# A two-layer decoder with routed experts on one core: streams in one piece, context products first, expert rows gathered by cards, the last four tiles added into the output

## The chip, the core and the metric

One core of a Trainium2 chip runs the whole program. It has five engines with a queue each: TensorE (PE; its weight loads are listed as PEld), VectorE (DVE), ScalarE (ACT), GpSimd (POOL) and SyncE (SP, which here only issues DMAs and reads registers). The engines run side by side and wait for each other through semaphores. The metric is the device time of one execution in microseconds, taken as the median of several runs.

## The reference

`x` is 16 x 256 x 256 in f32, the context 16 x 77 x 256. Six residual layers follow each other, each on a layer norm of x:

```
x = x + window_attention(norm(x))        # 16 heads, each token sees itself and the 8 tokens before
x = x + cross_attention(norm(x), ctx)    # 77 context rows, mask input (all ones)
x = x + ternary_ffn(norm(x))             # activations rounded to 8 bits by row, weights -1, 0, 1 packed in int32
x = x + linear_attention(norm(x))        # rope on q and k, elu + 1, running sums over the tokens
x = x + cross_attention(norm(x), ctx)    # causal in its first 77 rows
logits = norm(x) @ router_w.T            # 8 experts
probs = softmax(logits); weights, indices = top_k(probs, 2); weights /= weights.sum() + 1e-6
gate, up = split(norm(x) @ w13[e]); y_e = (silu(gate) * up) @ w2[e]
x = x + sum over the two chosen experts of weights * y_e
```

## The kernel before

The 16 batches run through four streams that are pipelined over the batches: A (window attention, lag 0), C0 (first cross attention and ternary layer, lag 1), L (linear attention, lag 2) and C1 (second cross attention and router, lag 3). Iteration `it` works on batch `it` in A, `it - 1` in C0, `it - 2` in L and `it - 3` in C1. Each stream has a head (layer norm, its transposes, for C0 and C1 the q projection too) and a body; the head of the next batch is issued in the iteration before. Every engine runs its share of each stream as a generator, one `yield` per step, and a string of letters per engine (`ORDER`, L1774) says in which order it takes the steps: a, b, c, d are the bodies of A, C0, L and C1, capitals the heads of the next batch. `run()` (L321) walks such a string, `iterate()` (L340) calls it for iterations -1 to 3 written out, for 4 to 14 in a hardware loop (`Fori`) and for 15 to 18 written out again. `FILL` (L1790) is the string for iterations -1 and 0, where x is a step of the context's keys and values for both cross attentions (`context()`); `DRAIN` (L1782) is that of iteration 18, where x is a step of the first expert tiles and p one of the late plan.

A stream's own steps depend on each other through semaphores (`after()`, L307). The head's reciprocal root (`rstd()`, L514, L319 to L530) runs on POOL, between VectorE's statistics (L1357, L1363) and ScalarE's normalisation (L639); PE then transposes (L921), ScalarE copies out of PSUM (L647), PE projects (L928, L936). C1's last steps are the router: logits on PE, `route()` on VectorE (L1580, some 38 small dependent operations for one batch), two rank products on PE (L1101, L1102), and on POOL four indirect DMAs (L575) that write the batch's normalised rows, each with token, gates and expert, twice into `sorted_rows`, sorted by expert.

The experts' work is 71 tiles (`NJ`) of 128 sorted rows. The plan (which expert, which first row) is made on VectorE. The first 52 tiles (`N_SURE`) are sure once batches 0 to 14 are routed; 8 (`N_DRAIN`) are interleaved with iteration 18, the rest run in a loop of two. For each tile ScalarE reads the first row's place into a register and loads 128 rows (L821, L822), PE transposes them (L1227) and multiplies (L1239, L1260), VectorE works out gate and target token (L1697, L1720), and POOL adds the result to `sum_scratch` in DRAM by an indirect DMA (L606) behind a tick (L604). Each such addition waits for the one before. Before the late tiles SP writes nine blocks of padding (L472, L474). When all 71 are added SP copies `sum_scratch` to the output in 16 DMAs (L488). SP also loads each batch's x (L406), context keys and values (L380 to L388, 14 DMAs a batch and stream) and the expert weights (L447, L448).

Of the kernel before, what the change touches and what calls it, by code (L numbers as in the profile page):

```python
# [14 lines left out]
P = 128  # L15
# [40 lines left out]
ROW = D + 4  # L56
C_TOK, C_G1, C_GD, C_E0 = D, D + 1, D + 2, D + 3
# [55 lines left out]
for _k, _w in TABLES.items():  # L113
# [9 lines left out]
_CROSS = {"kbd_in0": 64, "kbd_in1": 64, "v_in": 96, "q_ps": 1, "qT": 1, "s_ps": NUNIT,  # L123
# [9 lines left out]
    "C1": dict(_CROSS, mx=2, shift_p=2, r_ps=2, r_shift=1, r_exp=1, gates=1, pos=1, sorted=2 * TB * 16,  # L133
               stored=16, step=36),
# [5 lines left out]
def mega_kernel(nc, a, out):  # L140
    ctx = ExitStack()
    with ctx:
# [5 lines left out]
        hs_dram = nc.dram_tensor("sorted_rows", [E * CAP + P, ROW], F32).ap()  # L148
# [3 lines left out]
        build_layers(nc, ctx, a, acc_dram, v_dram, kT_dram, cv_dram, hs_dram, tab, table, next_row, out)  # L152


def build_layers(nc, held, a, acc_dram, v_dram, kT_dram, cv_dram, hs_dram, tab, table, next_row, out):

    with ExitStack() as ctx:
# [44 lines left out]
        tC1["h6"] = sb("h6_C1", [P, TB, ROW])  # L202
        tC1["posi"] = sb("posi_C1", [P, 2, TB], I32)
# [16 lines left out]

        hin = at_home("hin", [P, 2, ROW])
        hT = at_home("hT", [P, 2, KD, P])
        th = at_home("th", [P, 2, FF])
        inner = at_home("inner", [P, 2, FF])
        innerT = at_home("innerT", [P, 2, NC, P])
        y = at_home("y", [P, 2, D])
        pads = at_home("pads", [P, ROW])
        row_now = at_home("row_now", [1, E], I32)
        ticks = at_home("ticks", [P, 2])
# [4 lines left out]
        to = at_home("to", [P, 2], I32)  # L234
        mine = at_home("mine", [P, 2])
        gate = at_home("gate", [P, NJ])
        token = at_home("token_of", [P, NJ])
# [16 lines left out]
        mine_done, gate_sb = sem("mine_done"), sem("gate_sb")  # L254
        to_sb = sem("to_sb")
# [3 lines left out]
        PLAN_SURE, PLAN_LATE = 18, 18  # L259
        PAD_ROWS = 3 * P  # L260
        N_PADS = 2
# [59 lines left out]
        def run(eng, engine, stages, it, context, tiles, late):  # L321

            programs = {}
            if isinstance(it, int) and it in FILL:
                programs["x"] = context
# [7 lines left out]
            for turn in (FILL[it] if isinstance(it, int) and it in FILL else DRAIN if isinstance(it, int) and it == LAST else ORDER)[engine]:  # L333
                if turn in programs:
                    next(programs[turn])
            for turn, program in programs.items():
                if turn != "x" or it == max(FILL) or it == LAST:
                    assert next(program, "end") == "end", (engine, it, turn)

        def iterate(eng, engine, stages, context, tiles, late, between={}):  # L340

            for it in range(-1, max(LAG.values()) + 1):
                run(eng, engine, stages, it, context, tiles, late)
            with eng.Fori(max(LAG.values()) + 1, B - 1) as it:
                run(eng, engine, stages, it, context, tiles, late)
            for it in range(B - 1, B + max(LAG.values())):
                if it in between:
                    between[it]()
                run(eng, engine, stages, it, context, tiles, late)
# [5 lines left out]
        def _(sp):  # L355
# [8 lines left out]
            for q in (0, 1, 3, 2):  # L364
                sp.dma_start(w[:, 4 * q:4 * q + 4], a["proj"][:, 4 * q:4 * q + 4]).then_inc(w_in[q], 16)
                if q == 0:
                    for dst, src in (
# [1473 lines left out]
```

## Time and profile before

| | us |
|---|---|
| median of 3 runs | 1881.24 |
| lowest, highest | 1878.96, 1881.38 |
| the profiled execution | 1880.68 |
| its span | 1878.8 |
| PE busy | 1627.8 (87%) |
| VectorE, ScalarE, POOL busy | 1016.7, 771.9, 548.2 |

The span runs from the first to the last instruction that the profile shows. A row of a timeline gives start, duration, engine, line, operation and tiles, `xN` for N instructions joined, and in brackets how long the engine was idle before and what released it; "L1084" is line 1084 of the kernel before. PEclk is the mean granted TensorE clock, 1.00 being 2.4 GHz.

### The profile page before, as it was taken

How to read it: one execution, taken by the hardware profiler on the slowest of the kernel's cores; microseconds unless marked ns; L12 is line 12 of the kernel's file. 1: busy time of each engine (PE TensorE's matmuls, PEld its weight loads, DVE VectorE, ACT ScalarE, POOL GpSimd, SP SyncE). 2: the span in 40 equal slices, each digit the busy share in tenths (PEclk: the TensorE clock that was granted, in tenths of full speed). 3: DMA queues.
4: the chain of work that ended last, by engine and by line, in shares of the span. 5: the costliest groups of instructions: out<-in, count | busy, mean ns of one | idle time of the engine just before them, and what ended most of it. 6: DMA issues, size and time to landing. Idle time of an engine off the chain costs nothing. (4 is left out here: it accounts for less than half of the span.)

```text
span 1878.8 us, 32851 instructions
## 1 busy us (share of the span) xinstructions
PE 1627.8 (87%) x9842; PEld 1237.3 (66%) x9843; DVE 1016.7 (54%) x2911; ACT 771.9 (41%) x1786; POOL 548.2 (29%) x839
## 2 busy tenths in 40 slices
PE   3778898988989989889898898987869999999995
PEld 3656676866768768677686776855545556665563
DVE  1145576766767667685676866755354333333331
ACT  2334364463644636446265363533313233333331
POOL 2012224133242332422424324232112322222222
PEclk9878898999989999999899998988669999999998
DMA  5310111111101111011111111130061222222224
GB/s 172 81 34 17 20 22 23 27 31 29 22 21 29 27 29 22 21 40 16 29 22 26 35 15 30 26 147 21 8 224 35 51 42 45 44 43 42 45 45 109
DMA packets 201768, 82.96 MB, mean 44 GB/s; under 512 B 158212, under 2 KB 196596, under 8 KB 199924
## 3 DMA queue, kind: packets, MB, share of 16 engines
q1 hardware_dynamic: 173248, 49.96, 11.7%
q0 software_dynamic: 13296, 17.83, 5.5%
q10 hardware_dynamic: 15172, 14.50, 2.7%
q8 instruction: 28, 0.46, 0.1%
q14 instruction: 24, 0.20, 0.0%
HBM read 47.64 MB, written 38.80 MB: 46 GB/s over the span
## 5 line engine op out<-in xcount | busy, mean ns | idle before, releaser
L1239 PE MATMUL ps<-w_experts,hT 128*128 x568 | 263.4, 606 | 5.3 <-issue 2.6
L561 POOL TENSOR_TENSOR s_C<-s_C,small_C 128x616 f32<-128x616 f32 x64 | 84.7, 1324 | 413.1 <-DVE small_C L1438 413.1
L1239 PEld LDWEIGHTS ps<-w_experts,hT 128*128 128x128 f32 x568 | 103.2, 192 | 115.5 <-issue 115.3
L1710 DVE SCALAR_TENSOR_TENSOR th<-th,ps 128x512 f32<-128x512 f32 x71 | 48.8, 688 | 208.0 <-ACT th L839 208.0
L1036 PEld LDWEIGHTS ps<-vmain_C,pT_C 128*128 128x128 f32 x1024 | 132.8, 198 | 26.5 <-ACT pT_C L721 16.0
L1036 PE MATMUL ps<-vmain_C,pT_C 128*128 128x34 f32 x1024 | 136.3, 279 | 11.6 <-ACT pT_C L721 11.5
L1260 PE MATMUL ps<-w_experts,innerT 128*128 x568 | 136.1, 383 | 1.3 <-ACT innerT L853 0.8
L713 ACT ACTIVATE s_C<-s_C 128x512 f32<-128x512 f32 x128 | 80.9, 632 | 112.7 <-DVE s_C L1442 49.9
L606 POOL DMA_INDIRECT sum_scratch<-y,to x71 | 110.5, 1556 | 35.7 <-issue 35.7
L1260 PEld LDWEIGHTS ps<-w_experts,innerT 128*128 128x128 f32 x568 | 103.5, 192 | 13.6 <-issue 2.2
L1433 DVE TENSOR_TENSOR s_C<-ps,tab 128x616 f32<-128x616 f32 x32 | 25.6, 800 | 157.9 <-PE ps L1021 156.4
L921 PE MATMUL ps<-tab,h_C 128*128 128x128 f32 x192 | 42.7, 364 | 76.3 <-ACT h_C L639 76.3
L319 POOL TENSOR_TENSOR small_C<-tab 128x1 f32<-128x1 f32 x80 | 18.0, 225 | 305.7 <-DVE posi_C L1632 177.7
L928 PE MATMUL ps<-hT_C,w 128*128 128x256 f32 x256 | 96.0, 539 | 12.8 <-ACT hT_C L647 12.7
L1021 PE MATMUL ps<-kbd_C,qT_C 64*128 64x308 f32 x512 | 99.2, 476 | 7.6 <-DVE o_C L1455 3.1
L983 PE MATMUL ps<-pT_A,vw_A 128*128 128x96 f32 (+2 forms) x704 | 93.1, 294 | 9.2 <-DVE pT_A L1404 9.2
L604 POOL TENSOR_TENSOR ticks<-tab 128x1 f32<-128x1 f32 x71 | 13.1, 184 | 299.8 <-ACT y L846 294.3
L539 POOL TENSOR_TENSOR s_A<-s_A,small_A 128x1408 f32<-128x1408 f32 x16 | 41.0, 2562 | 197.3 <-DVE small_A L1400 197.3
L983 PEld LDWEIGHTS ps<-pT_A,vw_A 128*128 128x128 f32 x704 | 90.2, 209 | 12.7 <-issue 12.4
L720 ACT ACTIVATE pT_C<-ps 128x512 f32<-128x512 f32 x128 | 76.4, 597 | 47.8 <-PE ps L1030 47.5
L846 ACT ACTIVATE y<-ps,gate 128x256 f32<-128x256 f32 x71 | 33.7, 474 | 146.0 <-PE ps L1260 74.2
L928 PEld LDWEIGHTS ps<-hT_C,w 128*128 128x128 f32 x256 | 66.6, 274 | 35.0 <-ACT hT_C L647 22.9
(270 smaller groups left out, 3749.7 us busy)
## 6 DMA issues: line engine op xcount, KB each, us to landing
hin<-sorted_rows ACTq DMA_DIRECT2D x71, 130.0 KB, 2.1
w_experts<-in_w SPq DMA_DIRECT2D x8, 1024.0 KB, 10.5
vw_A<-v_scratch SPq DMA_DIRECT2D x256, 22.0 KB, 1.8
w<-in_proj SPq DMA_DIRECT2D x4, 1024.0 KB, 8.6
x_A<-in_x SPq DMA_DIRECT2D x16, 256.0 KB, 3.0
v_scratch<-v_A SPq DMA_DIRECT2D x16, 256.0 KB, 2.2
kbd_C<-keys_of_context SPq DMA_DIRECT2D x256, 9.6 KB, 1.6
sum_scratch<-x_out_C SPq DMA_DIRECT2D x16, 256.0 KB, 2.2
```

Of the source, the lines that this page charges most:

```text
L561: pool.tensor_tensor(t["s"][:, u % 2], t["s"][:, u % 2], mx.unsqueeze(2).broadcast_to([P, HH, SC]), ALU.subtract).then_inc(s["shift_p"], 1)
L606: pool.indirect_dma_start(acc_dram[0:rows, :], bass.IndirectOffsetOnAxis(ap=to[:, q:q + 1], axis=0), y[:, q], None, compute_op=ALU.add).th ...
L713: act.activation(pairs[:, :, 0:P], pairs[:, :, 0:P], ACT.Exp, scale=DH ** -0.5)
L720: act.activation(t["pT"][:, 0:NP4 * P], t["ps"][:, 0, :], ACT.Copy)
L921: last = pe.transpose(t["ps"][:, bank, kk * S + tile * P:kk * S + tile * P + P], src[:, tile, kk * P:(kk + 1) * P], ident)
L928: last = pe.matmul(t["ps"][:, bank, at:at + S], w[:, mat, k, half * P:(half + 1) * P], t["hT"][:, k, :], start=(k == 0), stop=(k == KD - 1))
L983: return pe.matmul(dst, t["vw"][:, j, half * P:(half + 1) * P], pT[:, j + 1 - n_j:j + 1, half, :, RADIUS:RADIUS + n_q], start=True, stop=True)
L1021: last = pe.matmul(t["ps"][:, g, 0:HG * SC], t["qT"][rows, half, tile * P:(tile + 1) * P], t["kbd"][rows, half], start=True, stop=True)
L1036: pe.matmul(o[:, r * 2 * DV:(r + 1) * 2 * DV], t["pT"][:, r * P:(r + 1) * P], t["vmain"][:, half * NP4 + r], start=(r == 0), stop=False, s ...
L1239: last = pe.matmul(gu[:, q, g], hT[:, q, k], w13(e, k, g), start=(k == 0), stop=(k == KD - 1))
L1260: last = pe.matmul(psY[:, q], innerT[:, q, c], w2(e, c), start=(c == 0), stop=(c == NC - 1))
L1710: dve.scalar_tensor_tensor(th[:, q], th[:, q], 1.0, gu[:, q, 0], ALU.add, ALU.mult).then_inc(gated_done, 1)
```

## The change

1. Setup. SP loads the weights' quarter 1 first, then the tables, then quarter 0; PE and ScalarE no longer wait for POOL's and VectorE's initial values before the context's keys and values. All seven first steps of these come ahead of A's own; the ternary weights are unpacked and transposed at the end of iteration 0 (letter i).
2. A, C0 and L run whole, head and body in the same iteration; only C1 keeps its head ahead (D). All order strings are new. C0's and C1's key and value loads are two steps.
3. `route()` leaves C1. C1 stores its normalised rows to `rows` in DRAM by SP and keeps its logits. Batches 0 to 11 are routed as one group in iterations 16 and 17 (letter r), batches 12 to 15 in iteration 18 (letter p). POOL scatters one card of 8 bytes (token, gate) per row and chosen expert, two indirect DMAs (L665) per step.
4. A tile's rows are gathered by POOL (L638) with the tokens on the tile's card, four tiles ahead. SP loads the cards of the 71 tiles one by one (L493 to L495): 40 before iteration 18, 31 at the end. ScalarE's loads and VectorE's gates and targets are gone. 40 tiles are sure (52 before), 14 are interleaved with iteration 18 (8 before).
5. The copy to the output waits for 67 tiles. The last four, of the sure ones, wait for the copy and add into the output itself.

The core of the diff:

```diff
+GROUPS = ((0, B - 4), (B - 4, B))
-N_SURE = ((2 * (B - 1) * S - E * (P - 1)) // P) // 2 * 2
+N_SURE = ((2 * GROUPS[0][1] * S - E * (P - 1)) // P) // 2 * 2
-N_DRAIN = 8
-N_EARLY = 8
+N_OUT = 4
+N_FIRST = N_SURE - N_OUT
+N_DRAIN = 14
+WHOLE = ("A", "C0", "L")
...
+        def whole(lane, n):
+            yield from lane(n, True)
+            yield from lane(n, False)
...
             for name, turn in zip(STREAMS, "abcd"):
-                for head in (False, True):
-                    n = it - LAG[name] + 1 if head else it - LAG[name]
-                    if not isinstance(it, int) or 0 <= n < B:
-                        programs[turn.upper() if head else turn] = stages[name](n, head)
+                n = it - LAG[name]
+                if not isinstance(it, int) or 0 <= n < B:
+                    programs[turn] = whole(stages[name], n) if name in WHOLE else stages[name](n, False)
+                if name not in WHOLE and (not isinstance(it, int) or 0 <= n + 1 < B):
+                    programs[turn.upper()] = stages[name](n + 1, True)
...
         def _(sp):
+            load_proj(1)
...
+            load_proj(0)
...
             def context():
+                load_all(1)
+                load_proj(3)
+                load_proj(2)
+                sp.wait_ge(init_pool, N_POOL)
...
+                        after(sp, t, "norm", n, 2)
+                        sp.dma_start(rows_dram[bass.ds(n * S, S), :].rearrange("(t p) c -> p t c", p=P), t["h6"][:, :, :]) \
+                          .then_inc(t["sem"]["rows_out"], 16)
...
+            def load_cards(i):
+                for lo, hi in (((0, N_FIRST), (NJ - N_OUT, NJ)), ((N_FIRST, NJ - N_OUT),))[i]:
+                    with sp.Fori(lo, hi) as j:
+                        row = sp.value_load(plan[0:1, 1, bass.ds(j, 1)], min_val=0, max_val=E * CAP)
+                        sp.dma_start(cards[:, bass.ds(j, 1)].rearrange("p o c -> p (o c)"), cards_dram[bass.ds(row, P), :]) \
+                          .then_inc(cards_in[i], 16)
...
             def other_weights():
+                sp.wait_ge(plan_step, PLAN_SURE)
+                sp.wait_ge(carded, 16 * N_CARDS[0])
+                load_cards(0)
                 for e in range(E // 2):
                     announce(e)
...
-            sp.wait_ge(added, 16 * NJ)
+            sp.wait_ge(added, 16 * (NJ - N_OUT))
             for b in range(B):
                 sp.dma_start(out[b], acc_dram[b * S:(b + 1) * S, :]).then_inc(out_stored, 16)
             sp.wait_ge(out_stored, 16 * B)
+            sp.wait_ge(added, 16 * NJ)
...
         def _(pool):
-                        for e in range(2):
-                            for tile in range(TB):
-                                pool.indirect_dma_start(
-                                    hs_dram[:, :], bass.IndirectOffsetOnAxis(ap=t["posi"][:, e, tile:tile + 1], axis=0),
-                                    t["h6"][:, tile, :], None).then_inc(s["sorted"], 16)
...
+            def gather(j, q):
+                if j < N_FIRST or j >= NJ - N_OUT:
+                    pool.wait_ge(cards_in[0], 16 * N_SURE)
+                else:
+                    pool.wait_ge(cards_in[1], 16 * N_LATE)
+                if j >= 2:
+                    pool.wait_ge(hT_ps, j - 1)
+                rows = GROUPS[0][1] * S if j < N_FIRST or j >= NJ - N_OUT else B * S + P
+                pool.indirect_dma_start(hin[:, q], None, rows_dram[0:rows, :],
+                                        bass.IndirectOffsetOnAxis(ap=cards[:, j, 0:1], axis=0)).then_inc(h_in[q], 16)
...
             def scatter(j, q):
+                if j == NJ - N_OUT:
+                    pool.wait_ge(out_stored, 16 * B)
...
+            def scatter_cards(i):
+                n = N_CARDS[i] // 2
+                pool.wait_ge(placed, i + 1)
+                for tile in range(n):
+                    for k in range(2):
+                        pool.indirect_dma_start(cards_dram[:, :], bass.IndirectOffsetOnAxis(ap=card_at[:, k, tile:tile + 1], axis=0),
+                                                card[:, tile, k, :], None).then_inc(carded, 16)
+                    yield
...
 ORDER = {
-    "Pool": "bdddbccbadbdDBCA",
+    "Pool": "dbcdadbcbcbadbD",
-    "TensorE": "dbabdccdbadbdcbdadbadbadbcdcadbcdbdbdbcbbcddaccadccabbDDBCBA",
+    "TensorE": "dbdcbcbdacbaadbadbcdbabdacdcbabdcdbcdbdbcdbdbcbcdacdcabbaDD",
...
 DRAIN = {
-    "Pool": "dddxdxxxdxxxx",
+    "Pool": "dxdxdxxxxxxxdxxxxxxxxxxxxxxxxxxxxxppppppppxx",
```

PE at the end of a loop turn, before: L936 with oT_L and oT_A are the output products of L and A, L1077 and L1084 the ternary layer of C0, `h_C` and `hT_C` the heads of C1 and then C0.

```order
L921 MATMUL ps<-tab,o_L 128x128 x4
L936 MATMUL ps<-w,oT_L 128x256 x4
L936 MATMUL ps<-w,oT_A 128x256 x4
L311 ISA
L1077 MATMUL ps<-identb,hq_C 128x128 x4
L1084 MATMUL ps<-ternT,hTb_C 128x256 x4
L921 MATMUL ps<-tab,h_C 128x128 x4
L928 MATMUL ps<-hT_C,w 128x256 x4
L921 MATMUL ps<-tab,h_C 128x128 x4
```

PE there after (L1155 and L1162 are the ternary layer, L1014 the output product, L999 and L1006 a head, L1100 the scores of a cross attention):

```order
L1155 MATMUL ps<-identb,hq_C 128x128 x4
L1162 MATMUL ps<-ternT,hTb_C 128x256 x4
L1014 MATMUL ps<-w,oT_A 128x256 x4
L999 MATMUL ps<-tab,h_C 128x128 x4
L1006 MATMUL ps<-hT_C,w 128x256 x4
L359 REGISTER_ALU
L359 COMPARE_AND_BRANCH
L1100 MATMUL ps<-kbd_C,qT_C 128x308 x2
L999 MATMUL ps<-tab,h_C 128x128 x4
L1100 MATMUL ps<-kbd_C,qT_C 128x308 x2
L999 MATMUL ps<-tab,h_L 128x128 x4
```

A's output product moved behind the ternary products, C0's and L's heads moved into the next turn, between C1's score products, and C1's second norm stands in that turn too.

POOL around the router's scatters in the loop, before (`small_C` is the head's rstd chain):

```order
L319 TENSOR_TENSOR small_C<-tab 128x1
L575 DMA sorted_rows<-h_C,posi_C 33920x260 x4
L319 TENSOR_TENSOR small_C<-tab 128x1
L523 TENSOR_SCALAR small_C<-small_C 128x2
L525 TENSOR_SCALAR small_C<-small_C 128x2
L527 TENSOR_TENSOR small_C<-small_C,tab 128x2
L530 TENSOR_TENSOR small_C<-small_C 128x2
```

POOL in iteration 17, after: L665 scatters cards, L606 is C1's shift of its scores, L621 L's rotation; below, L597 adds the bias and L638 gathers a tile's rows.

```order
L606 TENSOR_TENSOR s_C<-s_C,small_C 128x616
L665 DMA sorted_cards<-card,card_at 33920x2 x2
L621 TENSOR_TENSOR rotA_L<-rotA_L,rotB_L 128x512
L665 DMA sorted_cards<-card,card_at 33920x2 x2
L621 TENSOR_TENSOR rotA_L<-rotA_L,rotB_L 128x512
L665 DMA sorted_cards<-card,card_at 33920x2 x16
```

And at the start of iteration 18 (L647 and L656 are the tick and the addition of tile 0):

```order
L597 TENSOR_TENSOR x_out_L<-x_out_L,bo 128x512
L638 DMA hin<-rows,cards 128x256
L606 TENSOR_TENSOR s_C<-s_C,small_C 128x616
L638 DMA hin<-rows,cards 128x256
L606 TENSOR_TENSOR s_C<-s_C,small_C 128x616
L638 DMA hin<-rows,cards 128x256 x3
L647 TENSOR_TENSOR ticks<-tab 128x1
L656 DMA sum_scratch<-y,cards 3072x256
```

The scatters left the loop; 48 small ones stand in iterations 16 and 17, and the last C1's shifts stand behind the first gathers.

SP in iteration 18, before, from the last of the expert weights to the padding (L472 and L474):

```order
L447 DMA w_experts<-in_w 128x2048
L448 DMA w_experts<-in_w 128x1024
L472 TENSOR_LOAD row_now
L472 ISA x2
L474 ISA
L474 DMA sorted_rows<-pads 128x3x260
```

And after, from C1's last context load on, where L493 to L495 are a loop over 36 cards (a second one of four follows, and then the second half of the expert weights):

```order
L410 DMA vtail_C<-values_of_context 26x2x16 x4
L493 UNCONDITIONAL_BRANCH
L493 ISA
L494 TENSOR_LOAD plan
L494 ISA x2
L495 ISA
L495 DMA cards<-sorted_cards 128x2
L493 REGISTER_ALU
L493 COMPARE_AND_BRANCH
```

The card loads came in ahead of the second half of the expert weights.

## Rows read from the trace of the kernel before

**Rows 1.** Windows: stretch, length, busy PE, PEld, DVE, ACT, POOL, PEclk, DMA, GB/s.

```profile
299.20:1151.90 852.70, 761.81 (x5588) 628.14 (x5588) 590.75 (x1662) 423.65 (x1012) 285.13 (x462) 0.95 0.14 26
1151.90:1234.20 82.30, 74.09 (x508) 61.76 (x508) 53.56 (x153) 38.45 (x92) 25.91 (x43) 0.88 0.15 27
1234.20:1310.90 76.70, 58.22 (x384) 43.26 (x384) 44.82 (x141) 30.42 (x73) 24.14 (x42) 0.84 0.27 99
1310.90:1407.20 96.30, 67.96 (x335) 49.54 (x335) 42.14 (x135) 26.54 (x62) 18.57 (x28) 0.66 0.33 113
1407.20:1474.20 67.00, 59.89 (x230) 37.51 (x229) 29.21 (x122) 19.20 (x42) 16.40 (x22) 0.90 0.20 40
1474.20:1856.40 382.20, 377.02 (x1394) 229.36 (x1392) 121.41 (x375) 123.23 (x254) 111.08 (x128) 1.00 0.27 43
```

**Rows 2.** Timeline of all engines, start (start, duration, engine, operation, idle and releaser).

```profile
13.35 0.23 DVE L1313 CAST identb<-tab 128x128 bf16<-128x128 f32 x1 [13.35 <-DMA qT_C<-in_mask]
...
17.94 0.58 PE L912 MATMUL ps<-identb,s_C 64*128 64x64 bf16 x8 [17.94 <-DVE s_C L1331]
...
29.53 1.09 PE L921 MATMUL ps<-tab,h_A 128*128 128x128 f32 x4 [11.01 <-ACT h_A L639]
```

**Rows 3.** Timeline of PE in iteration 0.

```profile
40.76 1.89 PE L928 MATMUL ps<-hT_A,w 128*128 128x256 f32 x8
...
78.08 4.90 PE L983 MATMUL ps<-pT_A,vw_A 128*128 128x32 f32 x22 [9.20 <-DVE pT_A L1404]
```

**Rows 4.** Timeline of PE in one turn of the loop, at its two ends.

```profile
691.53 1.09 PE L921 MATMUL ps<-tab,h_C 128*128 128x128 f32 x4 [4.41 <-ACT h_C L639]
693.31 3.50 PE L928 MATMUL ps<-hT_C,w 128*128 128x256 f32 x8 [0.69 <-ACT hT_C L647]
...
756.98 0.36 PE L1101 MATMUL ps<-small_C,tab 128*128 128x16 f32 x2
...
763.20 0.61 PE L1084 MATMUL ps<-ternT,hTb_C 128*128 128x256 bf16 x4 [0.52 <-DVE hTb_C L1503]
```

**Rows 5.** Windows table, same columns, in the same turn of the loop.

```profile
690.00:691.00 1.00, 0.00 (x0) 0.00 (x0) 0.96 (x7) 0.70 (x2) 0.78 (x5) 0.50 0.30 61
...
696.50:763.90 67.40, 63.97 (x498) 52.91 (x496) 49.31 (x134) 34.87 (x85) 18.06 (x21) 1.00 0.11 20
```

**Rows 6.** Timeline of POOL at the end of that turn.

```profile
764.20 0.96 POOL L575 DMA_INDIRECT sorted_rows<-h_C,posi_C  x1 [0.31 <-issue]
...
766.75 0.20 POOL L530 TENSOR_TENSOR small_C<-small_C 128x2 f32<-128x2 f32 x1
```

**Rows 7.** View of one line, the router's scatters: duration, idle before, landing.

```profile
L575 POOL DMA_INDIRECT sorted_rows<-h_C,posi_C x64: 956/966/1244, 295.3 to 1458.9; - x64
...
  issue: 17.6, 64
...
DMA to landing us min/median/max: 2.4/2.6/7.0
```

**Rows 8.** Timeline of PE, the first expert tile.

```profile
1407.16 0.69 PE L1227 MATMUL ps<-tab,hin 128*128 128x128 f32 x2
```

**Rows 9.** Timeline of SP, the end of C1's last context loads.

```profile
1362.64 3.64 SPq L388 DMA_DIRECT2D vtail_C<-values_of_context  x4
```

**Rows 10.** Timeline of SP, the padding, in a short and a long window.

```profile
1384.69 3.09 SPq L474 DMA_DIRECT2D sorted_rows<-pads  x3
...
1384.69 15.48 SPq L474 DMA_DIRECT2D sorted_rows<-pads  x9
```

**Rows 11.** Timeline of all engines, end.

```profile
1854.37 1.99 PE L1260 MATMUL ps<-w_experts,innerT 128*128 x8 [0.79 <-ACT innerT L853]
...
1858.32 0.18 POOL L604 TENSOR_TENSOR ticks<-tab 128x1 f32<-128x1 f32 x1 [2.16 <-DMA sum_scratch<-y,to]
1858.96 1.55 POOL L606 DMA_INDIRECT sum_scratch<-y,to  x1 [0.46 <-issue]
1862.72 10.43 SPq L488 DMA_DIRECT2D out<-sum_scratch  x16
```

More of the change, by code:

```diff
@@ L319, in carry, with run @@
             eng.tensor_tensor(t["small"][:, col:col + 1], table("row"), table("row"), ALU.add)
-        def run(eng, engine, stages, it, context, tiles, late):
+        def whole(lane, n):
+            yield from lane(n, True)
+            yield from lane(n, False)
+        def run(eng, engine, stages, it, setup, context, route, tiles, late):
             programs = {}
             if isinstance(it, int) and it in FILL:
-                programs["x"] = context
+                programs["i"], programs["x"] = setup, context
+            if isinstance(it, int) and it in ROUTE:
+                programs["r"] = route
             if isinstance(it, int) and it == LAST:
@@ L348, in iterate @@
                     between[it]()
-                run(eng, engine, stages, it, context, tiles, late)
+                run(eng, engine, stages, it, setup, context, route, tiles, late)
         programs = ctx.enter_context(ExitStack())
@@ L618, in none @@
                 yield
-            iterate(pool, "Pool", {"A": stage_A, "C0": stage_cross(tC0, 0), "L": stage_L, "C1": stage_cross(tC1, 1)}, context(), tiles(), none())
+            iterate(pool, "Pool", {"A": stage_A, "C0": stage_cross(tC0, 0), "L": stage_L, "C1": stage_cross(tC1, 1)}, none(), context(), route(), tiles(), late())
             after(pool, tC1, "stored", B, 0)
-            with pool.Fori(0, (NJ - 1 - N_DRAIN) // 2) as i:
-                scatter(2 * i + N_DRAIN, 0)
-                scatter(2 * i + N_DRAIN + 1, 1)
-            scatter(NJ - 1, 0)
+            after(pool, tC1, "rows_out", B, 0)
+            for j in range(N_DRAIN, NJ):
+                if j + 4 < NJ:
+                    gather(j + 4, j % 2)
+                scatter(j, j % 2)
         @block.scalar
@@ L1276, in tiles, with route_part, route, late @@
                     yield
-            def none():
-                return
-                yield
-            iterate(pe, "TensorE", {"A": stage_A, "C0": stage_cross(tC0, 0), "L": stage_L, "C1": stage_cross(tC1, 1)}, context(),
-                    tiles(), none())
+            def route_part(i, bank):
+                n = NT if i == 0 else TB * (GROUPS[i][1] - GROUPS[i][0])
+                pe.wait_ge(gates, i + 1)
+                picked = chosen[:, 0:n].rearrange("p t e -> p (t e)")
+                pe.matmul(bank[:, 0:n * E], table("before"), picked, start=True, stop=True)
+                pe.matmul(bank[:, NT * E:(NT + n) * E], table("ones"), picked, start=True, stop=True).then_inc(route_ps, 1)
+                yield
+            def route():
+                after(pe, tA, "x_out", B, 0)
+                yield from route_part(0, tA["ps"][:, 0])
+            def late():
+                after(pe, tC1, "logits", B, 0)
+                yield from route_part(1, tC1["ps"][:, 0])
+            iterate(pe, "TensorE", {"A": stage_A, "C0": stage_cross(tC0, 0), "L": stage_L, "C1": stage_cross(tC1, 1)}, setup(), context(),
+                    route(), tiles(), late())
             def step(j, q):
@@ L1753, in late @@
                 assert done[0] == PLAN_SURE + PLAN_LATE, done
-            iterate(dve, "VectorE", {"A": stage_A, "C0": stage_cross(tC0, 0), "L": stage_L, "C1": stage_cross(tC1, 1)}, context(),
-                    tiles(), late())
+            iterate(dve, "VectorE", {"A": stage_A, "C0": stage_cross(tC0, 0), "L": stage_L, "C1": stage_cross(tC1, 1)}, setup(), context(),
+                    route(), tiles(), late())
             def step(j, q):
```

501 lines of the change are left out of this document (263 added, 238 removed).

## The prediction

> **What bounds the kernel now.** I read the table of stages first [rows 1]. TensorE (PE) is the engine to follow: in the eleven rolled iterations (299.2 to 1151.9, 77.5 us each) it is busy 69.3 us of each, and in the last 63 expert tiles 377.0 of 382.2, 6.07 us a tile. The stages between are thinner: 1234.2 to 1310.9 (iteration 16, up to C0's last batch) has 58.2 of 76.7, and 1310.9 to 1407.2 has 68.0 of 96.3 at a mean granted clock of 0.66. The last 22.4 us of the span have no PE at all [rows 11]. So a gain can come from five places: the start, the idle time of each iteration, the two thin stages and the tail. The timelines say what ends the waits there.
>
> At the start PE waits until 29.53 for ScalarE's normalised x, though the constants that the setup needs are there at 13.35 [rows 2]. The context's keys and values then stand between A's own products: A's first q/k product starts at 40.76 and the windows' wait of 9.2 us, on VectorE's softmax, ends at 78.08 [rows 3].
>
> In the loop all waits of a size stand at the wrap. After the ternary products (L1084) PE idles 4.41 us for C1's normalised h_C and 0.69 for its copy, and the eight L928 products behind take 3.50 us [rows 4]. The granted clock is 0.50 at 690.0, that is 1.2 instead of 2.4 GHz, after PE was idle from 687.1, while the other 67.4 us of the iteration run at 1.00 [rows 5]. h_C is late through POOL: the four row scatters of the router stand ahead of the head's rstd chain, the last at 764.20, and the chain ends at 766.95 [rows 6]. Those scatters wait for VectorE's routing chain.
>
> **The steady iteration.** One iteration from wrap to wrap is 77.4 us: 68.85 busy, 8.55 idle. The stretch of half clock, 6.9 us, holds about 4.3 busy, of which 2.15 is lost. Work at full clock is therefore 66.7, and the router's rank products (L1101 at 0.36 [rows 4], and as many of L1102 overlapping it) take some 0.4 of it: 66.3 stays. The new order puts A's output product behind C0's ternary one, and C1's head behind that. Walking PE along it with the waits that the same pairs have now, I find 0.5 to 0.9 at each of five handovers (the 0.52 ahead of L1084 and the 0.69 behind a copy are the patterns [rows 4]) and about 0.75 for C1's second head, which queues on POOL behind A's probabilities: 3.9 in all. I keep 2 us for a half clock after the thin stretch at the wrap. Sum 66.3 + 3.9 + 2 = 72.2. Bounds: 70.2 if the clock never falls, 77.4 if the order's own waits take the place of the one that goes. The 38 small VectorE operations of the old chain lie beside PE and are worth nothing by themselves. What they give is that nothing of the router stands ahead of the next head on POOL. Iterations 4 to 15 are twelve: 12 x 5.2 = 62. The twelfth takes 82.3 now [rows 1]; I take it like the others, which is 5 more.
>
> **The start.** The context's products wait for the first weights and constants alone, near 13.4, the constants' arrival now [rows 2]. The seven steps that now fill the time up to 40.76 are done before h_A arrives, near 24. A's first q/k product comes at 25.3 instead of 40.76: -15.5. The softmax wait stays. Setting up the ternary weights at the end of iteration 0 costs some 2.8 (0.58 of products [rows 2] and two handovers). The pipelined filling keeps -12 to -18, as the first iterations lose the interleaved heads' waits too; I take -18 for the end of A(3), 281 for 299.2. Bounds -12 and -22. So A(15) ends near 281 + 12 x 72.2 = 1147, against 1234.2: -87.
>
> **Iteration 16 and 17.** The group's routing (24 tiles in one chain of some 38 VectorE steps) lies beside other work. But POOL now issues 48 card scatters. One indirect DMA costs 0.97 and 0.27 of issue [rows 7], so each turn "r" (two) 2.5 us, and several stand ahead of rstd chains of C1 and C0: +4 to 5 there. Against it the iteration loses its own wrap wait. I take 70 for 76.7, so C0(15) ends at 1217 (before 1310.9). Call that moment T; there the lead is largest, 94.
>
> From T on the change costs. Before, the first expert tile starts 96.3 after T, held up by little but L's and C1's own work [rows 1, 8]. After, the first gather needs the 40 sure cards in SBUF, and SP loads these one by one. SP comes to them after C1's last context loads. Now these end at 1362.64 + 3.64, T + 55.4 [rows 9]; with the iteration some 5 longer by POOL's scatters, T + 60.5. The price of one card, a register load and a DMA whose address it gives, is that of the pad stores: 3.09 us for the first three, 15.48 for nine [rows 10], so 1.03 to 1.72. In a loop its turn comes on top, which no row shows. I take 1.5, nearer the first three, since the nine fall into a stage with a third of the DMA engines' time in use [rows 1] and the cards come before those weights: 40 x 1.5 = 60. Bounds 40 x 1.03 = 41 and 40 x 2.1 = 84. Then a gather of 1.24, 2.6 to its landing [rows 7] and a handover: first tile at T + 126, for T + 96.3. C1(15) can't fill this: its shift on POOL is queued behind gather 0, so DVE and PE of C1(15) wait with it. PE idles 50 to 60 us here.
>
> The price of a card is where the Trainium skill speaks against the change: "DMA: Bandwidth & Descriptors", section "Latency and other measured facts", gives a register load (tensor_load) a floor of about 600 ns. The trace's first three pad stores hold one each and take 1.03 altogether [rows 10], so it need not be more than the 1.5 above; if it came on top of 1.2 for issue and turn, a card would be 1.8, and the estimate with that page's figure is 12 us later for the whole.
>
> **The tiles.** 71 x 6.07 = 431. Before, 67.0 went by for the first 8 tiles [rows 1], 18.4 more than 8 x 6.07, for C1's rest. That stays, and as C1 was held up, some 6 more. ScalarE's loads and VectorE's gates go, but neither bounds the tile: PE does. POOL has per tile a gather (1.24), a tick (0.64 with its issue) and a scatter (1.55) [rows 11], under 4 of 6.07. The late routing costs: 16 card scatters (16 x 1.24 = 20) stand in POOL's queue ahead of scatter 13, and the y buffers cover about 8 of it: +12, bounds 4 and 20. Sum from the first tile: 431 + 18.4 + 6 + 12 = 467. PE ends at T + 126 + 467 = T + 593 = 1810; before, T + 545.5 = 1856.4. So 47 of the lead of 94 are given back.
>
> **The tail.** PE ends at 1856.36, the last scatter's tick waits for the scatter before until 1858.32, and the copy is issued at 1862.72 and fills the rest, 15.9 to the end of the span [rows 11]: 22.4. After, the copy starts once the fifth scatter from the end has landed, four tiles earlier, near PE's end - 15.6, and ends about at PE's end. Then four scatters one behind the other. The distance of tick and copy (1858.32 to 1862.72) says 4.4 for one: 17 after PE's end instead of 22.4, so -5. If the scatters started with the tiles it would be -16; if the copy is slowed by gathers and scatters, 0.
>
> **Sum.** 1810 + 17 = span 1827. The profiled run is 1880.68 against a span of 1878.8 and a median of 1881.24, so 1.9 to 2.4 lies outside: **1829 us**, -2.8%.
>
> **Rivals.**
> - No half clock at the wrap: 70.2 an iteration, 12 x 2 = 24 less, 1805. For it: PE's idle stretches would be under 1 us each, and the granted clock falls now after one of over 4 [rows 4, 5]. Against: several in a row make a thin stretch.
> - Cards at 2.1 each, as in the dearer pad stores with a loop's turn: 24 more, 1853.
> - Slower. Streams in one piece put each head behind its own batch's predecessor: C0's and L's heads need A's and C0's last output, which the old order had an iteration ahead. If that wait (residual, statistics, rstd on POOL, normalisation, two products: the 4.41 of now) returns at the wrap, the iteration stays at 77.4 and the 12 x 5.2 = 62 go, while cards and late routing still cost 47: 1829 + 62 = 1891. It decides from 76.5 us an iteration on (52 / 12 = 4.3 above mine). Against it: between A's output and C0's head stand C1's score products.
> - The change doesn't do what it says at the end: the copy runs no earlier, since it waits for SP's last cards or the scatters lag: +5, 1834, within the forecast's own range.
>
> **Chances.** Forecast's case, 1813 to 1843: 0.5. No half clock: 0.2. Dear cards: 0.16. Slower: 0.11. Within 0.2%, 3.8 us, about what a measurement can tell: 0.03. The range reaches from the second case with the cards at their lower bound (1805 - 19, about 1785) to 1878, short of the slower case. Faster 0.86, same 0.03, slower 0.11.
>
> **What would show it.** Right: PE's first context product near 13.4; an iteration of 70 to 74 with no wait over 2 us at the wrap; a gap of PE near T + 60 to T + 126 in which SP issues 40 card loads, 1.5 us apart; the copy of the output beside the last four tiles, and four scatters 4.4 apart behind it. Wrong: an iteration over 76, cards outside 1.0 to 2.1 us, a tile period above 6.1, or a start that is late by DMA (the constants behind the weights).

## The result, and the profile after

The changed kernel takes 1820.08 us (median of four runs, 1816.97 to 1822.94) against 1880.65 for the kernel before, also over four: a ratio of 0.968, interval 0.966 to 0.970. Forecast were 1829 us and a range of 1785 to 1878. The profiled execution has a span of 1816.9; the sum of the prediction was a span of 1827. The 10 us between are small only because larger misses of both signs cancel. The windows, cut at A's last outputs of batches 3 and 15, at C0's last output and at the first tiles, with the columns of [rows 1]:

```profile
278.50:1109.60 831.10, 789.73 (x6048) 644.76 (x6048) 615.38 (x1381) 465.40 (x1093) 254.61 (x445) 1.00 0.14 25
1109.60:1199.10 89.50, 64.52 (x380) 48.69 (x380) 50.11 (x147) 28.66 (x69) 32.86 (x44) 0.77 0.25 81
...
1199.10:1265.00 65.90, 45.83 (x272) 32.01 (x272) 31.48 (x84) 20.79 (x48) 42.36 (x55) 0.73 0.06 11
1265.00:1332.90 67.90, 8.98 (x26) 5.20 (x26) 3.19 (x4) 4.50 (x11) 5.77 (x5) 0.50 0.16 45
```

Twelve iterations take 831.1, 69.26 each, at a granted clock of 1.00; before, eleven took 852.7 at 0.95, 77.5 each [rows 1]. Iteration 16 takes 89.5, for 76.7 before. In the last window PE is busy 9.0 of 67.9. In the table T is C0's last output, as in the prediction.

| stretch of the span | before | forecast | after | after less forecast |
|---|---|---|---|---|
| start, to A's fourth output | 299.2 | 281 | 278.5 | -2.5 |
| twelve iterations | 935.0 | 866 | 831.1 | -35 |
| to C0's last output (T) | 76.7 | 70 | 89.5 | +19.5 |
| to the first tile | 96.3 | 126 | 133.8 | +8 |
| first tile to the end | 471.6 | 484 | 484.0 | 0 |

The start, PE's timeline (answers to [rows 2, 3]):

```profile
13.70 6.19 PE L1280 MATMUL ps<-at_L,w 128*128 128x308 f32 x16 [13.70 <-DMA qT_C<-in_mask]
...
26.22 1.97 PE L1006 MATMUL ps<-hT_A,w 128*128 128x256 f32 x8 [1.59 <-ACT hT_A L722]
...
63.61 4.90 PE L1062 MATMUL ps<-pT_A,vw_A 128*128 128x32 f32 x22 [9.20 <-DVE pT_A L1497]
```

The context's products start with the constants, A's first q/k product comes 14.5 us earlier than at 40.76, and the softmax wait stays at 9.20. The end of a turn of the loop, PE's timeline (answers to [rows 4]), and the window of one whole turn:

```profile
690.85 0.61 PE L1162 MATMUL ps<-ternT,hTb_C 128*128 128x256 bf16 x4 [0.52 <-DVE hTb_C L1599]
694.62 1.99 PE L1006 MATMUL ps<-hT_C,w 128*128 128x256 f32 x8 [0.69 <-ACT hT_C L722]
697.64 0.79 PE L1100 MATMUL ps<-kbd_C,qT_C 64*128 64x308 f32 x4 [1.02 <-ACT qT_C L777]
```

```profile
693.10:762.50 69.40, 65.99 (x506) 53.75 (x505) 51.57 (x116) 38.76 (x91) 21.21 (x38) 1.00 0.14 25
```

The wait of 4.41 for h_C at the wrap is gone (one of 0.84 for C1's second norm stands later in the turn), and the head's projection takes 1.99 instead of 3.50. Iteration 16 and the hole ahead of the tiles, PE's timeline:

```profile
1129.05 1.40 PE L1100 MATMUL ps<-kbd_C,qT_C 64*128 64x308 f32 x4 [9.49 <-DMA kbd_C<-keys_of_context]
...
1195.09 0.61 PE L1155 MATMUL ps<-identb,hq_C 128*128 128x128 bf16 x4 [3.39 <-DVE hq_C L1596]
...
1329.11 1.09 PE L1108 MATMUL ps<-tab,s_C 128*128 128x128 f32 x4 [52.92 <-ACT rest_C L791]
...
1332.89 0.66 PE L1299 MATMUL ps<-tab,hin 128*128 128x128 f32 x2 [2.48 <-DMA hin<-rows,cards]
```

SP's queue over the same time (L476 is an expert weight, L399 the keys, L495 the cards):

```profile
1110.49 0.43 SPq L476 DMA_DIRECT2D w_experts<-in_w  x1
...
1113.69 3.83 SPq L399 DMA_DIRECT2D kbd_C<-keys_of_context  x8
...
1265.41 58.16 SPq L495 DMA_DIRECT2D cards<-sorted_cards  x40
```

and POOL's, where C1's shift stands behind gather 0:

```profile
1325.78 1.08 POOL L638 DMA_INDIRECT hin<-rows,cards  x1 [58.65 <-DMA cards<-sorted_cards]
1326.89 1.23 POOL L606 TENSOR_TENSOR s_C<-s_C,small_C 128x616 f32<-128x616 f32 x1
```

The tail, POOL's timeline (answers to [rows 11]):

```profile
1780.66 0.19 POOL L647 TENSOR_TENSOR ticks<-tab 128x1 f32<-128x1 f32 x1 [4.28 <-ACT y L909]
1794.53 1.57 POOL L656 DMA_INDIRECT out<-y,cards  x1 [13.68 <-DMA out<-sum_scratch]
1798.42 0.19 POOL L647 TENSOR_TENSOR ticks<-tab 128x1 f32<-128x1 f32 x1 [2.33 <-issue]
1799.07 1.55 POOL L656 DMA_INDIRECT out<-y,cards  x1 [0.46 <-POOL ticks L647]
```

The first scatter into the output was ready at 1780.9, when its tick ended, and waits 13.68 for the copy; the others follow 4.5 to 4.6 apart.

### The profile page after: what moved, and what is told of

Same layout as the page of the kernel before. It is cut to its first block and busy times, and to the rows that moved or that the text cites. A ratio compares the mean times of both kernels' runs of the same rounds, so it can differ in the third digit from the quotient of the medians.

```text
span 1816.9 us, 31142 instructions
## 1 busy us (share of the span) xinstructions
PE 1576.3 (87%) x9786; PEld 1184.4 (65%) x9787; DVE 951.5 (52%) x2137; ACT 775.8 (43%) x1771; POOL 613.2 (34%) x894
## 3 DMA queue, kind: packets, MB, share of 16 engines
q1 hardware_dynamic: 185920, 51.05, 12.5%
## 5 line engine op out<-in xcount | busy, mean ns | idle before, releaser
L606 POOL TENSOR_TENSOR s_C<-s_C,small_C 128x616 f32<-128x616 f32 x64 | 77.9, 1218 | 400.2 <-DVE small_C L1531 400.1
L638 POOL DMA_INDIRECT hin<-rows,cards x71 | 70.9, 999 | 222.0 <-DMA sum_scratch<-y,cards 133.2
L1100 PE MATMUL ps<-kbd_C,qT_C 64*128 64x308 f32 x512 | 107.7, 499 | 37.9 <-ACT qT_C L777 17.2
L1108 PE MATMUL ps<-tab,s_C 128*128 128x128 f32 x512 | 83.7, 288 | 58.2 <-ACT rest_C L791 52.9
L1108 PEld LDWEIGHTS ps<-tab,s_C 128*128 128x128 f32 x512 | 60.9, 152 | 80.5 <-issue 68.2
L656 POOL DMA_INDIRECT sum_scratch<-y,cards x67 | 107.8, 1608 | 14.2 <-issue 13.4
L1100 PEld LDWEIGHTS ps<-kbd_C,qT_C 64*128 64x128 f32 x512 | 40.9, 195 | 87.6 <-issue 56.3
L1547 DVE RECIPROCAL small_C<-ps 128x8 f32<-128x8 f32 x128 | 26.4, 206 | 131.5 <-PE ps L1117 129.3
L1062 PE MATMUL ps<-pT_A,vw_A 128*128 128x96 f32 (+2 forms) x704 | 84.9, 278 | 10.4 <-DVE pT_A L1497 9.2
L1046 PE MATMUL ps<-kg_A,qbd_A 128*128 128x64 f32 x704 | 86.9, 276 | 0.7 <-ACT v_A L750 0.7
L1046 PEld LDWEIGHTS ps<-kg_A,qbd_A 128*128 128x128 f32 x704 | 82.5, 192 | 7.5 <-issue 6.3
```

The lines of the kernel that those rows point to most:

```text
L606: pool.tensor_tensor(t["s"][:, u % 2], t["s"][:, u % 2], mx.unsqueeze(2).broadcast_to([P, HH, SC]), ALU.subtract).then_inc(s["shift_p"], 1)
L638: pool.indirect_dma_start(hin[:, q], None, rows_dram[0:rows, :], bass.IndirectOffsetOnAxis(ap=cards[:, j, 0:1], axis=0)).then_inc(h_in[q], 16)
L656: pool.indirect_dma_start(sums, bass.IndirectOffsetOnAxis(ap=cards[:, j, 0:1], axis=0), y[:, q], None, compute_op=ALU.add).then_inc(added, 16)
L1046: last = pe.matmul(t["ps"][:, b % 2, u % 8 * 2 * WIN:(u % 8 + 1) * 2 * WIN], t["qbd"][:, half, j].rearrange("p h q -> p (h q)"), t["kg"][: ...
L1062: return pe.matmul(dst, t["vw"][:, j, half * P:(half + 1) * P], pT[:, j + 1 - n_j:j + 1, half, :, RADIUS:RADIUS + n_q], start=True, stop=True)
L1100: last = pe.matmul(t["ps"][:, g, 0:HG * SC], t["qT"][rows, half, tile * P:(tile + 1) * P], t["kbd"][rows, half], start=True, stop=True)
```

## The experiments

Ratios are against the kernel before, run on the same chip; the changed kernel's is 0.968 (0.966 to 0.970). The experiments stand in the order of the stages that they are about: the loop, iteration 16, the start of the tiles, the tail. Cuts show the main lines of each edit, `...` marks what is left out.

**1. The kernel before, scatters behind the heads.**

```diff
-    "Pool": "bdddbccbadbdDBCA",
+    "Pool": "bdddbccbadbDBCAd",
```

> The kernel before with one letter moved: in the loop POOL issues the router's four row scatters behind the heads' rstd chains of C1, C0, L and A instead of ahead of them. Theory (what costs at the wrap is that the scatters stand ahead of the next head on POOL): the 4.41 us wait for h_C goes, the clock doesn't fall, an iteration takes 70.5 to 72.5 instead of 77.5 and the whole 1800 to 1822 us. Rival (the old order of heads and bodies and VectorE's routing chain set the iteration, the streams must be in one piece): the iteration stays at 76 to 78, the whole within 10 us of 1881.

1841.65 us, ratio 0.980 (0.977 to 0.983). An iteration takes 75.0. Both expectations missed, the result lies between them. PE's timeline, and POOL's:

```profile
675.98 0.63 PE L921 MATMUL ps<-tab,h_C 128*128 128x128 f32 x4 [2.96 <-ACT h_C L639]
677.30 3.63 PE L928 MATMUL ps<-hT_C,w 128*128 128x256 f32 x8 [0.69 <-ACT hT_C L647]
```

```profile
747.63 0.19 POOL L319 TENSOR_TENSOR small_C<-tab 128x1 f32<-128x1 f32 x1 [15.13 <-DVE small_C L1363]
```

With the scatters out of the way POOL waits for VectorE's statistics of L's output, and PE still idles 2.96 behind them, with 3.63 for the head's projection after it (granted clock 0.76 from 675.9 to 683.0). The scatters were the wait that ended last, and they hid another that ended 1.5 us earlier. Of the change's 8.3 us per iteration (77.5 to 69.26) they account for 2.5.

**2. The changed kernel, POOL kept busy ahead of C1's head.**

```diff
+                        if i == 1:
+                            after(pool, t, "var", n, 1)
+                            for b in range(7):
+                                pool.tensor_tensor(burn[:, 2 * b:2 * b + 2], table("ones")[:, 0:2], table("power"), ALU.pow)
                         rstd(t, n, 0, True)
```

> The changed kernel with seven extra POOL operations of about 0.7 us, some 5 us in all as the four scatters took, between C1's statistics and its head's rstd chain. Their result isn't used. Theory: the wait for h_C on PE comes back at 3 to 5 us, the granted clock falls behind it as it did in the kernel before, an iteration goes from 69.2 to 74 to 77, the whole to 1875 to 1905 us. Rival (the new order of streams has room there): less than 2 us an iteration, under 1845 us in all, and no stretch of half clock.

1908.06 us, ratio 1.016 (1.012 to 1.020), and 75.1 an iteration: as the theory had it for the iteration, 3 us over its range in all. POOL's timeline (`burn` are the added operations), then PE's:

```profile
656.27 5.06 POOL L597 TENSOR_TENSOR burn<-tab 128x2 f32<-128x2 f32 x7 [6.50 <-DVE small_C L1461]
```

```profile
664.17 0.63 PE L1004 MATMUL ps<-tab,h_C 128*128 128x128 f32 x4 [4.28 <-ACT h_C L719]
665.49 3.57 PE L1011 MATMUL ps<-hT_C,w 128*128 128x256 f32 x8 [0.69 <-ACT hT_C L727]
```

5.06 us on POOL cost 5.8: 4.28 of idle PE, and the head's projection takes 3.57 again for 1.99. So the new order has less than 1 us of room at this place (5.06 less 4.28); that POOL is free there is necessary to it.

**5. The kernel before with the scatters behind the heads as in 1, and besides L's output product ahead of A's last window products.** The cut shows the second edit alone.

```diff
-    "TensorE": "...cbbcddaccadccabbDDBCBA",
+    "TensorE": "...cbbcddacccdcaabbDDBCBA",
```

> The kernel before with the scatters behind the heads as in the first experiment (75.0 us an iteration there, a wait of 2.96 for h_C, now behind the statistics of L's output), and besides L's output product taken ahead of A's last 2.6 us of window products on PE. Theory (what is left of the difference to the changed kernel, 75.0 against 69.2, is the order: L's output must come early enough to cover the head's chain): the wait for h_C falls by about 2 us, the clock's fall goes or shortens, an iteration takes 71 to 73.5, the whole 1800 to 1825. Rival (the waits only move, to L's normalised output ahead of its product): 74.5 to 76, the whole 1835 to 1850.

1921.92 us, ratio 1.023 (1.020 to 1.026), and 79 to 83 an iteration. Both expectations missed. PE's timeline:

```profile
698.12 0.66 PE L921 MATMUL ps<-tab,o_L 128*128 128x128 f32 x4 [2.18 <-DVE o_L L1571]
699.46 3.25 PE L936 MATMUL ps<-w,oT_L 128*128 128x256 f32 x8 [0.33 <-ACT oT_L L789]
...
706.91 1.99 PE L936 MATMUL ps<-w,oT_A 128*128 128x256 f32 x8 [1.40 <-ACT oT_A L685]
...
713.22 0.65 PE L921 MATMUL ps<-tab,h_C 128*128 128x128 f32 x4 [2.96 <-ACT h_C L639]
```

PE now waits 2.18 for L's output and 1.40 for A's, needs 3.25 for L's eight products where A's eight take 1.99, and the wait for h_C is the same 2.96. VectorE's timeline says why that wait stays:

```profile
709.16 0.42 DVE L1503 TENSOR_SCALAR hTb_C<-ps 128x512 bf16<-128x512 bf16 x1 [4.72 <-PE ps L1077]
...
709.57 0.24 DVE L1363 BATCH_NORM_AGGREGATE small_C<-small_C 128x2 f32<-128x6 f32 x2
```

The last step of the head's statistics (L1363) stands in VectorE's order behind the ternary layer's copy, and waits with it for PE, however early L's output is. That order was not moved in any run of the kernel before. In the changed kernel it is the other way round, as VectorE's timeline of the turn above shows:

```profile
757.11 0.69 DVE L1463 TENSOR_TENSOR x_out_L<-ps,x_out_C 128x512 f32<-128x512 f32 x1 [1.06 <-PE ps L1014]
...
758.90 0.24 DVE L1456 BATCH_NORM_AGGREGATE small_C<-small_C 128x2 f32<-128x6 f32 x2
759.72 0.42 DVE L1599 TENSOR_SCALAR hTb_C<-ps 128x512 bf16<-128x512 bf16 x1 [0.57 <-PE ps L1155]
```

There the normalised h_C is ready at 762.0, 4.9 us after VectorE took up L's output, for 5.9 in experiment 1; and on PE 5.6 us lie between the end of L's output product and C1's head, for 3.1 in experiment 1, since A's last window products stand in between. So PE has work while the head's chain runs. Of the 5.7 us from 75.0 to 69.26, PE's rows give 4.6 to this place (the wait of 2.96 and the 1.64 of the slower projection) and 0.4 to the rank products. The traces show this. No run moves these orders one by one, so how the gain divides among VectorE's order, PE's order and the streams in one piece stays open.

**3. First expert weights at iteration 17.**

```diff
-                    {B: first_weights, LAST: other_weights})
+                    {B + 1: first_weights, LAST: other_weights})
```

> The changed kernel with the first half of the expert weights (4 MB) loaded at the start of iteration 17 instead of iteration 16. Theory A (the weights' transfer holds up the context loads of C0's and C1's last batches, and this is the first half of the 20 us that iteration 16 takes beyond the others): the 9.5 us wait of PE for the keys goes, the stage from A's last output to C0's last goes from 89.5 to 79 to 81, the whole is 8 to 11 us faster, 1809 to 1812. Theory B (the group's routing on VectorE and POOL sets iteration 16, the keys' wait is beside it): the stage stays over 86, and the whole moves by less than 4 us.

1811.61 us, ratio 0.965 (0.962 to 0.968). The times alone don't part it from the changed kernel; the stage does, and it falls as theory A had it:

```profile
1110.80:1189.20 78.40, 62.28 (x380) 48.61 (x380) 49.83 (x147) 28.64 (x69) 32.81 (x44) 0.79 0.09 12
```

78.4 instead of 89.5, and the wait for the keys is gone. In the changed kernel the weights' eight DMAs (6.3 MB by the trace, not the 4 of the expectation) stand ahead of C0's last keys in SP's order, and these keys take 12.6 us in the median from issue to landing, for 1.6 over all of the program; in the kernel before, C0's last loads had been issued an iteration earlier, with its head.

**6. Besides (with the edit of 3), the group's routing out of iteration 16.** The letters r of iterations 16 and 17 all stand at the end of iteration 17, on every engine.

```diff
-        "Pool": "dbcddbcbcbrrrrdrrbrrrDr",
+        "Pool": "dbcddbcbcbdbD",
```

> The changed kernel with the first expert weights loaded at iteration 17 and all steps of the group's routing moved out of iteration 16, to the end of iteration 17, so that the tiles start later; only the stage from A's last output to C0's last is looked at. It was 89.5, and 78 to 80 with the weights late. Theory (the routing's steps on VectorE, 54 for the group with the plan, and the card scatters on POOL hold C0 and C1 up): 66 to 71. Rival (without A the iteration is bound by C0's and C1's own chains of waits): 76 to 80. The whole is 20 to 60 us slower than the changed kernel in both cases.

The window from A's last output to C0's last:

```profile
1112.00:1172.20 60.20, 50.12 (x376) 37.94 (x376) 40.40 (x101) 29.23 (x70) 15.68 (x31) 0.97 0.08 15
```

The stage takes 60.2, less than the theory's 66; the whole 1872.36, ratio 0.997 (0.995 to 0.998), as the tiles start 55 us later than in the changed kernel. So the group's routing costs iteration 16 some 18 us, and the weights some 11. Of the 18, 6 are idle time of PE (16.1 in experiment 3, 10.1 here). The other 12 are busy time, 62.3 for 50.1: 1.7 for the routing's own four products, and some 10 because the same products run at a mean granted clock of 0.79 instead of 0.97. The profile of the changed kernel shows one place of the idle time, VectorE's timeline:

```profile
1190.93 0.73 DVE L1583 TENSOR_SCALAR h_C<-xa_C,small_C 128x256 f32<-128x256 f32 x2 [5.37 <-POOL small_C L572]
```

C0's second norm waits 5.37 for a root that POOL has queued behind four card scatters.

**4. The first eight cards by themselves.**

```diff
+        cards_in.append(pads_out)
...
-                load_cards(0)
+                load_cards(2)
                 for e in range(E // 2):
                     announce(e)
+                load_cards(0)
...
-                if j < N_FIRST or j >= NJ - N_OUT:
+                if j < 8:
+                    pool.wait_ge(cards_in[2], 16 * (3 + 8))
+                elif j < N_FIRST or j >= NJ - N_OUT:
...
```

> The changed kernel where the first eight cards have a semaphore of their own, and the first gathers wait for these alone; the other 32 sure cards follow behind the announcement of the first weights. Theory (PE's hole of 53 us is the 40 serial card loads, 1.45 us each): the first tile starts 32 x 1.45 = 46 us earlier, near 1286, and the whole ends 40 to 48 us earlier, 1772 to 1780. Rival (the last batch of C1 takes the freed time, since it now runs beside the first tiles without a hole for either): under 25 us, 1795 or more.

1771.81 us, ratio 0.944 (0.941 to 0.947): the fast end of the theory's range. PE's timeline:

```profile
1275.03 1.09 PE L1114 MATMUL ps<-tab,s_C 128*128 128x128 f32 x4 [7.58 <-ACT rest_C L795]
...
1276.12 0.63 PE L1305 MATMUL ps<-tab,hin 128*128 128x128 f32 x2
```

The hole shrinks from 52.92 to 7.58, and the rest, 485.4 us to the end, is as long as in the changed kernel (484.0). The first tile comes at 1276.1 instead of 1332.9; 6.3 of these 56.8 us were there at T already, in this execution (the fastest of the four, 1763.32), so 50.5 are left for the cards.

**9. C1's last batch ahead of the tiles.** In each string of `DRAIN` all d first.

```diff
-    "Pool": "dxdxdxxxxxxxdxx...
+    "Pool": "ddddxxxxxxxxxxx...
```

> The changed kernel with all steps of C1's last batch ahead of the tiles' in iteration 18, on every engine (the four letters d of POOL's string, for one, stand before its first gather). Theory (the batch could run in the hole of 53 us, and only its place in the queues behind gather 0 keeps it out): C1's last output comes near 1315 instead of 1365, before the cards, the first five tiles no longer lose 11 us to it, the whole is 8 to 14 us faster, 1806 to 1812. Rival (the batch alone takes as long as the hole and delays the first tile): 1818 or more.

1811.81 us, ratio 0.963 (0.961 to 0.966): within the theory's range. C1's last output comes at 1317.3, and PE then waits for the cards alone:

```profile
1338.59 0.66 PE L1299 MATMUL ps<-tab,hin 128*128 128x128 f32 x2 [13.39 <-DMA hin<-rows,cards]
```

From there to the end it is 471.5 instead of 484.0, so C1's rest beside the tiles was worth 12.5.

**7 and 8. The tail.** First all tiles added into the scratch and the copy after the last, as in the kernel before; then eight tiles instead of four added into the output:

```diff
-            sp.wait_ge(added, 16 * (NJ - N_OUT))
+            sp.wait_ge(added, 16 * NJ)
...
-                if j == NJ - N_OUT:
-                    pool.wait_ge(out_stored, 16 * B)
...
-                    sums = out.rearrange("b s d -> (b s) d")[0:GROUPS[0][1] * S, :]
+                    sums = acc_dram[0:GROUPS[0][1] * S, :]
```

> The changed kernel with all 71 tiles added into the scratch and the copy to the output after the last, as before the change. By the prediction's term for the tail this is 5 us slower, 1825. By the trace of the changed kernel (the copy holds the scatters up for 13.7 us, with two buffers for y PE then waits 7.7, and four scatters 4.6 apart follow) the copy beside the last tiles hides next to nothing, and it is within 3 us of 1820.

```diff
-N_OUT = 4
+N_OUT = 8
```

> The changed kernel with the last eight tiles instead of four added into the output, so that the copy starts four tiles earlier. Theory (the copy's cost is the wait it puts on the scatters; scatters at 4.6 us catch up with tiles at 6.0 if enough tiles are left behind it): PE still waits 7 to 9 us in the middle, but the end follows PE's end as without a copy; 6 to 10 us faster, 1810 to 1814. Rival (copy and scatters slow each other, or the backlog stays): within 3 us of 1820.

1825.13 us, ratio 0.972 (0.967 to 0.976), and 1819.74, ratio 0.967 (0.963 to 0.971). The first median lies where the prediction's term of 5 us would have it, but the runs spread over 15 and 17 us and the intervals overlap with the changed kernel's: the times decide nothing. The 6 to 10 us that the theory gave to eight tiles don't show. Part of the spread lies ahead of the tail: A's outputs of batches 0 and 1 are 66.9 apart in the profile of eight tiles, 63.2 in the other two. In the profiles, from the first tile to the end, four tiles take 484.0, the copy at the end 482.5, eight 480.7. By these, one execution of each, the copy beside the last four tiles gains nothing. Eight tiles, POOL's timeline and PE's:

```profile
1781.83 1.60 POOL L656 DMA_INDIRECT out<-y,cards  x1 [15.05 <-DMA out<-sum_scratch]
```

```profile
1787.02 0.66 PE L1299 MATMUL ps<-tab,hin 128*128 128x128 f32 x2 [5.34 <-ACT innerT L932]
```

The wait for the copy and the hole in PE are there as well, only earlier, with tiles behind them in which the scatters catch up.

**10 and 11. Together.** Experiments 3 and 4, and then 8 besides.

> The third and fourth experiments together: first expert weights at iteration 17, first eight cards with a semaphore of their own. Theory (the two losses lie one behind the other, iteration 16 and the start of the tiles): the gains add, 8.5 + 48 below 1820, 1760 to 1768. Rival (the weights, loaded later, are now late for the first tiles, or the cards only wait longer): 1768 to 1775.

> The same with the last eight tiles added into the output instead of four. From the first tile to the end the profiles gave 480.7 us with eight, 484.0 with four: 0 to 4 us faster than the one before, 1757 to 1766. Rival (no difference): within 1.5 us of it.

1765.02 us, ratio 0.938 (0.936 to 0.940), and 1759.31, ratio 0.936 (0.933 to 0.939). The first two gains add, as the theory had it: 8.5 + 48.3 below 1820.1 is 1763. For eight tiles the intervals overlap again; the medians differ by 5.7 and the stretch from the first tile to the end by 6.3 (486.1 and 479.8). The last version beats the kernel before by 6.4% and the changed one by some 60 us.

## Why the prediction was right, and where it was wrong

**The sign and the stages of gain and loss: right.** The lead comes from the start and the loop, and the cards and the late routing give part of it back: at T it was 111.8 us (forecast 94), at the end 61.9 (forecast 52).

**The start: right to 2.5 us.** PE's first context product at 13.70, A's q/k product at 26.22 for 25.3.

**The iteration: wrong by 3 us, the term "2 us for a half clock".** It measured 69.26, and the first rival (70.2, no half clock) was the case that came. Work was 65.99 and idle 3.4 in the turn shown, for 66.3 and 3.9 forecast; the clock stays at 1.00. The wrap is thin, but its idle pieces are about 1 us or less; in experiments 1 and 2, with one of 2.96 and of 4.28 ahead of it, the projection took 3.6 again. And the prediction gave the gain to POOL's queue, with nothing of the router ahead of the next head; experiment 1 shows 2.5 of 8.3 for that alone. The head's chain had a second wait, on VectorE's statistics, that ended 1.5 us before the first, and that goes only with the new orders. So the iteration's 72.2 came near for a reason that was in part another.

**Iteration 16: wrong by 20 us, the largest miss of any one iteration.** The step "I take 70 for 76.7" counted two rstd chains behind card scatters, 4 to 5 us. It left out two things. The expert weights' loads now stand ahead of the last keys, since C0's head has no iteration's lead any more (11 us, experiment 3). And the routing's dependent steps on VectorE and POOL lie in C0's and C1's own chains, with no A to cover them (18 us with the scatters, experiment 6); some 10 of these are the lower granted clock, which the prediction had feared in the loop and had no term for here. "Lies beside other work" did not hold in this stage. For the loop, where the prediction put the old routing chain on VectorE at nothing, no run tests it.

**The cards: right.** 58.16 for 40, 1.45 each for 1.5; they start 66.3 after T for 60.5, behind C1's last context loads, which end at T + 64.9; first tile at T + 133.8 for 126. From the first gather to the first tile 7.1 us pass, where the prediction had 3.8 and a handover: the second half of the expert weights is issued at 1324.11, just ahead of that gather. In experiment 4, where it is issued 46 us after the gather, 4.4 pass. "PE idles 50 to 60": 52.92. That C1's last batch can't fill the hole because of its place in the queues, experiment 9 shows: moved ahead, it runs there, and PE then waits 13.39 for the cards. What the Trainium skill gives in "DMA: Bandwidth & Descriptors", section "Latency and other measured facts", as a floor of about 600 ns for a register load doesn't hold here; the view of that line decides:

```profile
L494 SPq TENSOR_LOAD <-plan x71: 262/270/539, 1264.3 to 1519.8; - x71
```

**The tiles: the sum right by misses that cancel, its terms not.** C1's rest, put at 24.4, measures 12.5 (experiment 9). The late routing, put at 12 with 20 as its bound, takes about 18: four distances between tiles of 15.5, 10.2, 9.0 and 7.6 instead of 6.0. The term went by POOL's card scatters; the routing's VectorE chain stands ahead of a tile's own step, and that the prediction did not count. PE's timeline:

```profile
1441.48 1.09 PE L1322 MATMUL ps<-tab,inner 128*128 128x128 f32 x4 [6.30 <-DVE inner L1822]
...
1458.78 0.69 PE L1299 MATMUL ps<-tab,hin 128*128 128x128 f32 x2 [3.79 <-DMA hin<-rows,cards]
```

**The tail: wrong, -5 was about 0 by the profiles (experiment 7; the times leave it open).** The four scatters are 4.6 apart for 4.4 forecast. But the wait for the copy reaches PE: with two buffers for y it stands still in the last tiles, 7.73 us ahead of its last product. So PE ends 470.0 after the first tile for 467, and 14.0 follow for 17:

```profile
1799.49 3.45 PE L1332 MATMUL ps<-w_experts,innerT 128*128 x8 [7.73 <-ACT innerT L932]
```

That is the price of the last rival (+5), which the prediction kept as a side case, but not by its condition: the copy did run early, at 1778.61, beside the last tiles. The step that failed is that the scatters' wait for it would cost PE nothing.

## What to carry to other kernels

When a wait goes, look for the second latest thing the waiting instruction needs: here it came 1.5 us before the first, and a wait of 4.41 shrank to 2.96. A stage that runs once, between a full loop and its tail, has no cover: price every dependent step moved there as if it lay on the path, ask whether PE's granted clock holds, and look at which transfers now stand ahead of the loads it waits for. Where a consumer waits for a batch of serial loads, let it wait for the first few: eight of forty cards under a semaphore of their own gave 48 us, more than three quarters of what the whole change gave.

## What the runs showed of the hardware

A register load with a DMA behind it took SP 1.45 us a turn in a hardware loop (the cards), and 1.10 in straight code (the padding after the change, nine stores of which the last needs no load):

```profile
1456.55 9.90 SPq L517 DMA_DIRECT2D sorted_cards<-pads  x9
```

The load itself took 0.27 in the median of the cards; in the kernel before, while the expert weights were on the move, 0.68 in the median and up to 1.23. An indirect scatter of 128 cards of 8 bytes took POOL as long as one of 128 rows of 1040 bytes: 0.958 against 0.966 in the median [rows 7].
